# Whole rows of x in one transfer of 1 MB, another split of the ring, and another order of all programs

## The chip, the cores and the metric

The kernel runs on all 8 cores of one Trainium2 chip. The metric is the device time of one launch, that of the slowest core, in microseconds (us). PE is TensorE, DVE is VectorE, ACT is ScalarE, POOL is GpSimd, SP is SyncE (the queue that issues all transfers).

## What is computed

```python
xn = _layernorm(x, axis=-1)                       # x: (2, 2048, 2048) f32
q = jnp.transpose(xn, (2, 0, 1))                  # per position: 2 entries of 2048 channels
scores = jnp.einsum('lnc,lmc->lnm', q, q) / scale # 2 x 2 scores for each position
s = xn + jnp.transpose(jnp.einsum('lnm,lmc->lnc', softmax(scores), q), (1, 2, 0))
base_out = xn @ W_base.T + b_base                 # W_base: (2048, 2048)
weights = sparsemax(xn @ W_router.T + b_router)   # 8 experts of rank 16
g = silu(base_out + sum_e weights_e * (xn @ lora_A_e) @ lora_B_e)
out = x + s * g
```

Two things are computed that have different needs. The product with W_base needs only the core's own rows, the scores of a position need all rows of x.

## The kernel before

A core owns a quarter of the channels and a half of the positions (the columns). x comes to it as 32 tiles of 128 rows by 2048 columns, turned so that its own 8 tiles come first and its own 1024 columns stand first. Tiles 2p and 2p+1 are a pair: the same channels of entry 0 and entry 1.

**What is done with a tile.** `stats` (DVE, L847 and L850) or `row_sums` and `row_squares` (ACT, for tiles 10, 12, 16, 19, 23, 25, 28) take the mean and variance over all 2048 columns; `factors` (POOL, L474 to L493, eight small steps) make the scale from them. The own tiles 0 to 7 are normalised, transposed by PE (L1259) and cut into a high and a low f16 part (`tile_hi` on ACT, `tile_lo` on DVE). For every pair p, the own half of the columns goes on: `entry0` (ACT, L661; for p from 4 on), `products` (DVE, L1009 and L1011, or L1002 and L1004), `diff_squared` (ACT, L666), `fold(r)` (POOL, L504, two additions, for pairs 2r and 2r+1) and `reduce(r)` (PE, L1346), which sums over rows into the bank `red`. After `reduce(7)` come `dots` (PE, L1355) and `weights_of_entries` (DVE, L978 to L994). Only then can the tail begin: for each of 16 output groups f, `put_together` (POOL), `difference`, `half_s` and `times_gate` (DVE, L1017, L1025, L1033), `add_x` (POOL or DVE, L1041), and the store.

**The weights.** W comes in 8 blocks of 128 output columns, each in two halves (`load_w(b, h)`, L289) into two raw buffers. `squares(b, h)` (ACT, L595 and L598), `total(b)` (PE, L1327) and `block_scale(b)` (DVE) make a scale; `weights_hi` (ACT) and `weights_lo` (DVE, L914) make the two f16 parts. `load_w(b, h)` may be issued when `weights_lo(b - 2, h)` is done. `base(f, first, end)` is a piece of the product of output group f with W: three matmuls for each of its k steps (L1383 to L1385). One full group has 16 steps.

**Where x lies.** Slots of 4 KB for each partition: `xo` has 10 for the own halves of the tiles, `xr` has 5 for the rest. Each half comes by a transfer of its own of 512 KB (`load_own(t)`, L275; `load_rest(t)`, L283) with a semaphore of its own. The own half of tile t waits until tile t - 10 is folded (first two of each four) or reduced (last two); the rest of tile t waits until tile t - 5 has its stats or is transposed.

**What sets the order.** Every engine has one program, written out by hand as a list of calls, and runs it in that order; an instruction that waits holds all behind it. SP is such a program too: a load that waits for its slot holds every later load. What the change touches are these five lists, the two load functions, and the functions that name x's buffers or their semaphores (`own_cols`, `rest_cols`, `final`, `row_sums`, `stats`).

Of the kernel before, what the change touches and what calls it, by code (L numbers as in the profile page):

```python
# [15 lines left out]
def build(nc, x_nat, w_t, a_t, r_t, lora_b, bias_t, b_router, x_t, out_t):  # L16
# [24 lines left out]
    XRING, RESTRING, FRING, GRING, WRING, RAWRING, TPBANKS, ZBANKS, BNRING = 10, 5, 8, 12, 3, 2, 3, 3, 4  # L41
# [13 lines left out]
    DVE_NORMS = 2  # L55
    GRAMS = 2
# [3 lines left out]
    with ExitStack() as ctx:  # L60
# [3 lines left out]
        def sem(name):  # L64
            return ctx.enter_context(nc.semaphore(name))
# [9 lines left out]
        xo = sb("xo", [P, XRING, HL])  # L75
        xr = sb("xr", [P, RESTRING, L - HL])
# [66 lines left out]
        s_xr = [sem(f"s_xr{k}") for k in range(RESTRING)]  # L143
# [51 lines left out]
        def own_cols(t):  # L195
            return xo[:, t % XRING, :]

        def rest_cols(t):
            return xr[:, t % RESTRING, :]
# [27 lines left out]
        def final(f):  # L227

            slot = xo[:, f % FRING, :]
            half = f % FRING % 2 * CH  # L230
            return xr[:, f % FRING // 2, half:half + CH], slot[:, 0:CH], slot[:, CH:CH + CH // 2]
# [33 lines left out]
        def _(sp):  # L265
            def load_own(t):
                before = t - XRING
# [7 lines left out]
                sp.dma_start(own_cols(t), x_nat[t][:, 0:HL]).then_inc(s_xo[t % XRING], 16)  # L275

            def load_rest(t):
# [5 lines left out]
                sp.dma_start(rest_cols(t), x_nat[t][:, HL:L]).then_inc(s_xr[t % RESTRING], 16)  # L283
# [50 lines left out]
            load_own(2)  # L334
            load_rest(2)
            load_rest(3)
            load_own(3)
            load_own(4)
            load_vectors()
            load_w(2, 0)  # L340
            load_w(2, 1)
            load_own(5)
            load_b(1)
            load_rest(4)
            load_rest(5)
# [1233 lines left out]
```

## Time and profile before

| | us |
|---|---|
| median of 3 runs | 266.22 |
| lowest and highest run | 263.92, 266.87 |
| the profiled execution itself | 265.18 |
| its span on the slowest core (core 2) | 263.4 |
| spans of the eight cores | 255.7 to 263.4 |

The span goes from the first to the last instruction of a core; the execution's time has 1.8 us around it. All positions below are us from the start of core 2's span. Busy times of PE come from modelled ends, so the timeline's starts are the safer thing to read.

### The profile page before, as it was taken

The numbers are of one execution on the slowest core, as the hardware profiler recorded it, in microseconds if no ns is written. First come the engines' busy times: TensorE is split into PE (matmuls) and PEld (weight loads), VectorE is DVE, ScalarE is ACT, GpSimd is POOL, SyncE is SP. The second block draws the span as 40 slices with busy tenths as digits, with TensorE's granted clock in tenths as the row PEclk, the third lists the DMA queues.
The fourth block names the chain that finished last, engine by engine and source line by source line (L and its number), as shares of the span: only waits on it lengthen the run. The fifth ranks groups of instructions, "written<-read, shape, count | busy, mean of one in ns | idle before, by whom it ended". The sixth has DMA issues, their size and how long they took to land.

```text
span 263.4 us, 4501 instructions; the slowest of 8 cores (255.7 to 263.4 us)
## 1 busy us (share of the span) xinstructions
PE 238.7 (91%) x1567; PEld 140.3 (53%) x1567; DVE 229.0 (87%) x396; ACT 155.4 (59%) x258; POOL 128.2 (49%) x227
## 2 busy tenths in 40 slices
PE   0488899999999999799999999999579999999992
PEld 0267788989785654344434443443234444444681
DVE  0699999999899989879999896949675899999996
ACT  1038399398799996787979788197594410110100
POOL 2330022269404743707851987167485864585740
PEclk9999999999999999999999999999959999999999
DMA  5999999999996999999999867994203013918523
GB/s 97 290 272 332 236 258 272 209 187 326 260 142 130 281 174 289 277 230 300 259 185 278 246 159 208 165 338 177 80 0 99 23 60 73 303 66 254 176 106 122
DMA packets 17302, 52.27 MB, mean 198 GB/s; under 512 B 2176, under 2 KB 2688, under 8 KB 17280
## 3 DMA queue, kind: packets, MB, share of 16 engines
q1 hardware_dynamic: 17280, 51.99, 72.8%
q8 instruction: 13, 0.21, 0.4%
q14 instruction: 9, 0.07, 0.1%
HBM read 47.78 MB, written 4.19 MB: 197 GB/s over the span
## 4 chain that ended last, share of the span: by engine, by line
DVE 51%; DMA 15%; issue 9%; DVEq 8%; ACT 6%; POOL 4%; PE 4%; SPq 1%; POOLq 0%; ACTq 0%
DVE bn L847 13%; DMA xr<-x_nat 13%; DVE xo L1025 8%; DVE yt_lo L924 5%; DVEq L849 4%; DVE xo L1017 4%; DVE w_lo L914 4%; DMA xo<-x_nat 3%; ACT xo L661 2%; DVE xo L1011 2%; DVE xo L1004 2%; DVE mv L850 2%; ACT junk L624 2%; POOL rsq L478 1%; DVE xo L1002 1%
## 5 line engine op out<-in xcount | busy, mean ns | idle before, releaser
L1384 PE MATMUL z<-yt_lo,w_hi 128*128 128x512 f16 (+2 forms) x304 | 103.0, 343 | 0.2 <-issue 0.2
L1383 PE MATMUL z<-yt_hi,w_hi 128*128 128x512 f16 (+2 forms) x304 | 103.1, 344 | 0.0
L1385 PE MATMUL z<-yt_hi,w_lo 128*128 128x512 f16 (+2 forms) x304 | 102.9, 343 | 0.0
L504 POOL TENSOR_TENSOR xo<-xo 128x1024 f32<-128x1024 f32 x16 | 40.1, 2522 | 41.3 <-DVE xo L1011 25.2
L1383 PEld LDWEIGHTS z<-yt_hi,w_hi 128*128 128x128 f16 x304 | 30.5, 100 | 27.8 <-issue 4.6
L1385 PEld LDWEIGHTS z<-yt_hi,w_lo 128*128 128x128 f16 x304 | 30.0, 99 | 26.1 <-issue 1.4
L1384 PEld LDWEIGHTS z<-yt_lo,w_hi 128*128 128x128 f16 x304 | 30.0, 99 | 24.8 <-issue 1.6
L847 DVE BATCH_NORM_STATS2 bn<-xo 128x6 f32<-128x512 f32 x50 | 31.4, 671 | 12.1 <-DMA xo<-x_nat 12.1
L677 ACT ACTIVATE g<-z,bias,unscale 128x512 f32<-128x512 f32 (+1 forms) x16 | 11.8, 756 | 41.4 <-PE z L1395 41.4
L847 DVE BATCH_NORM_STATS2 bn<-xr 128x6 f32<-128x512 f32 x50 | 31.9, 679 | 3.6 <-DMA xr<-x_nat 3.6
L474 POOL TENSOR_SCALAR ve<-mv 128x2 f32<-128x2 f32 (+1 forms) x20 | 8.2, 408 | 52.2 <-DVE mv L850 44.1
L645 ACT ACTIVATE yt_hi<-tp 128x512 f16<-128x512 f32 x32 | 17.4, 591 | 19.2 <-PE tp L1259 19.2
L1279 PE MATMUL hb<-a_hl,yt_hi 128*128 128x272 f16 x128 | 23.3, 279 | 1.3 <-issue 1.1
L1025 DVE SCALAR_TENSOR_TENSOR xo<-xo,hp 128x256 f32<-128x256 f32 x32 | 23.9, 785 | 0.0
L514 POOL TENSOR_TENSOR xo<-yt_hi,yt_lo 128x512 f32<-128x512 f16 x16 | 20.4, 1294 | 6.6 <-PE red L1346 3.4
L914 DVE SCALAR_TENSOR_TENSOR w_lo<-w_raw,scale,w_hi 128x1024 f16<-128x1024 f32 (+1 forms) x20 | 22.2, 1130 | 1.2 <-ACT w_hi L607 1.2
L520 POOL TENSOR_TENSOR xo<-xo,xr 128x512 f32<-128x512 f32 x11 | 16.1, 1467 | 14.4 <-DVE xo L1033 9.0
L1281 PE MATMUL hb<-a_hl,yt_lo 128*128 128x136 f16 x128 | 22.8, 223 | 0.0
L607 ACT ACTIVATE w_hi<-w_raw,scale 128x1024 f16<-128x1024 f32 (+1 forms) x20 | 18.9, 966 | 4.7 <-DVE scale L885 4.6
L924 DVE TENSOR_TENSOR yt_lo<-tp,yt_hi 128x512 f16<-128x512 f32 x32 | 20.3, 676 | 0.0
L666 ACT ACTIVATE xo<-xo 128x1024 f32<-128x1024 f32 x16 | 16.5, 1048 | 5.4 <-DVE xo L1011 5.3
L1009 DVE SCALAR_TENSOR_TENSOR xo<-xo,rstd 128x1024 f32<-128x1024 f32 x12 | 17.1, 1421 | 2.7 <-ACT xo L661 2.7
(145 smaller groups left out, 382.6 us busy)
## 6 DMA issues: line engine op xcount, KB each, us to landing
xo<-x_nat SPq DMA_DIRECT2D x32, 512.0 KB, 10.3
xr<-x_nat SPq DMA_DIRECT2D x32, 512.0 KB, 11.6
w_raw<-w_t SPq DMA_DIRECT2D x16, 512.0 KB, 13.7
xr<-x_t SPq DMA_DIRECT2D x16, 256.0 KB, 4.2
out_t<-xo SPq DMA_DIRECT2D x15, 256.0 KB, 3.0
g<-a_t SPq DMA_DIRECT2D x2, 512.0 KB, 11.6
b_pre<-lora_b SPq DMA_DIRECT2D x1, 320.0 KB, 10.9
out_t<-xo SPq DMA_DIRECT2D x2, 128.0 KB, 1.9
```

Source lines behind the costliest of these rows:

```text
L504: q.tensor_tensor(second, second, first, ALU.add).then_inc(s_fold, 1)
L514: q.tensor_tensor(final(f)[1], yt_hi[:, ob, tokens(tb)], yt_lo[:, ob, tokens(tb)], ALU.add)\
L607: a(w_hi[:, b % WRING, part], w_raw[:, b % RAWRING, part], ACT.Copy, scale=scale[:, 2 + b:3 + b])\
L847: v.bn_stats(bn[:, slot, c, :], chunks(t, CH)[c])
L914: v.scalar_tensor_tensor(out=w_lo[:, b % WRING, part], in0=w_raw[:, b % RAWRING, part], scalar=one, in1=w_hi[:, b % WRING, part], op0=ALU. ...
L924: v.tensor_tensor(yt_lo[part], tp[i % TPBANKS][:, :].rearrange("p (k r) -> p k r", k=4), yt_hi[part], ALU.subtract).then_inc(s_lo, 1)
L1025: v.scalar_tensor_tensor(out=y, in0=d, scalar=hp[:, n * OB + ob:n * OB + ob + 1], in1=y, op0=ALU.mult, op1=ALU.add).then_inc(s_s, 1)
L1279: mm(hb[:, 0:2 * AUG], yt_hi[:, k, t * P:(t + 1) * P], a_hl[:, k, :, :].rearrange("p h r -> p (h r)"), start=(k == 0), stop=False)
L1281: last = mm(hb[:, 0:AUG], yt_lo[:, k, t * P:(t + 1) * P], a_hl[:, k, 0, :], start=False, stop=(k == KB - 1))
L1383: mm(out, w_hi[:, w, ks], yt_hi[:, k, cols], start=(k == 0 and (start == 0 or f == GROUPS - 1)), stop=False)
L1384: mm(out, w_hi[:, w, ks], yt_lo[:, k, cols], start=False, stop=False)
L1385: mm(out, w_lo[:, w, ks], yt_hi[:, k, cols], start=False, stop=False)
```

## The change

1. One buffer `xs` of 15 slots takes the place of `xo` and `xr`: 9 slots for own halves, 6 for the rest. It has the size of the two before.
2. Tiles 0 and 1 still come in two transfers. From tile 2 on `load_tile(t)` fetches both halves by one transfer of 1 MB with one semaphore. It waits for both slots: the own slot of tile t - 9 and the rest slot of tile t - 6. `wait_rest` makes readers of the rest wait for that semaphore.
3. The five programs are in another order.

```diff
-    XRING, RESTRING, ... = 10, 5, ...
+    XRING, RESTRING, ... = 9, 6, ...
...
-        xo = sb("xo", [P, XRING, HL])
-        xr = sb("xr", [P, RESTRING, L - HL])
+        xs = sb("xs", [P, XRING + RESTRING, HL])
...
+        def wait_rest(engine, t):
+            if t < SPLIT:
+                engine.wait_ge(s_xr[t], 16)
+            else:
+                engine.wait_ge(s_xo[t % XRING], 16 * (t // XRING + 1))
...
+            def load_tile(t):
                 before = t - XRING
                 if before >= 0:
                     if before // 2 % 2 == 0:
                         sp.wait_ge(s_fold, 2 * (before // 4) + before % 2 + 1)
                     else:
                         sp.wait_ge(s_red, before // 4 + 1)
                     if before < OWN:
                         sp.wait_ge(s_tp, tp_index(before, NQ - 1) + 1)
-                sp.dma_start(own_cols(t), x_nat[t][:, 0:HL]).then_inc(s_xo[t % XRING], 16)
-
-            def load_rest(t):
                 before = t - RESTRING
                 if 0 <= before < OWN:
                     sp.wait_ge(s_tp, tp_index(before, NQ - 1) + 1)
                 elif before >= 0:
                     wait_stats(sp, before)
-                sp.dma_start(rest_cols(t), x_nat[t][:, HL:L]).then_inc(s_xr[t % RESTRING], 16)
+                first, second = t % XRING, XRING + t % RESTRING
+                sp.dma_start(xs[:, first:second + 1:second - first, :], x_nat[t].rearrange("p (h c) -> p h c", h=2))\
+                    .then_inc(s_xo[t % XRING], 16)
...
@@ SyncE's program, tail
             load_xt(2)
+            load_xt(3)
+            load_xt(4)
+            load_xt(5)
             store(0)
...
-            load_xt(14)
-            load_xt(15)
             store(8)
             store(9)
             store(10)
             store(11)
+            load_xt(14)
+            load_xt(15)
...
@@ GpSimd's program
             factors(4, 1, True)
+            fold(0)
             factors(5, 1, True)
-            fold(0)
...
             pair_factors(9)
+            fold(4)
             pair_factors(10)
             pair_factors(11)
-            fold(4)
             fold(5)
...
@@ ScalarE's program, end of the x stream
             squares(7, 0)
+            squares(7, 1)
             diff_squared(14)
-            squares(7, 1)
+            diff_squared(15)
             weights_hi(6, 0)
-            diff_squared(15)
...
@@ TensorE's program
             lora(4)
-            base(5, 0, 14)
             reduce(3)
-            base(5, 14, 16)
+            base(5, 0, 16)
...
             lora(6)
-            base(7, 0, 10)
-            total(5)
-            base(7, 10, 14)
             reduce(4)
-            base(7, 14, 16)
+            base(7, 0, 2)
+            total(5)
+            base(7, 2, 16)
...
-            base(10, 8, 14)
+            base(10, 8, 12)
             reduce(7)
+            base(10, 12, 14)
+            dots()
             base(10, 14, 16)
-            dots()
             lora(10)
```

On SP, this is what stands before, from the rest of tiles 22 and 23 to that of tile 31 (L283 and L275 are loads of x, L289 of W, here the two halves of block 5):

```order
L283 DMA xr<-x_nat 128x1024 x2
L289 DMA w_raw<-w_t 128x1024
L283 DMA xr<-x_nat 128x1024 x2
L275 DMA xo<-x_nat 128x1024 x2
L289 DMA w_raw<-w_t 128x1024
L283 DMA xr<-x_nat 128x1024 x2
L275 DMA xo<-x_nat 128x1024 x5
L283 DMA xr<-x_nat 128x1024 x3
L275 DMA xo<-x_nat 128x1024
L283 DMA xr<-x_nat 128x1024
```

And this stands there now, from tile 8 on (L295 is a load of x, L302 of W: the two halves of block 4, those of block 5, and the four of blocks 6 and 7):

```order
L295 DMA xs<-x_nat 128x2x1024 x5
L302 DMA w_raw<-w_t 128x1024 x2
L295 DMA xs<-x_nat 128x2x1024 x12
L302 DMA w_raw<-w_t 128x1024 x2
L295 DMA xs<-x_nat 128x2x1024 x7
L302 DMA w_raw<-w_t 128x1024 x4
```

The two halves of block 5 stood apart, with loads of tiles 24 and 25 around them; now they follow each other, after tile 24 and ahead of tiles 25 to 31.

On VectorE, this stands before from the own half of tile 20 on (L847 and L850 are stats, L914 the remainders of W: block 3's two, then block 4's first; L1009 and L1011 are `products`):

```order
L847 BN_STATS bn<-xo 128x6 x2
L914 SCALAR_TENSOR_TENSOR w_lo<-w_raw,scale,w_hi 128x1024
L912 SCALAR_TENSOR_TENSOR b_lo<-b_pre,scale,b_hi 128x128
L914 SCALAR_TENSOR_TENSOR w_lo<-w_raw,scale,w_hi 128x1024
L847 BN_STATS bn<-xr 128x6 x2
L850 BN_AGGR mv<-bn 128x2
L847 BN_STATS bn<-xo 128x6 x2
L847 BN_STATS bn<-xr 128x6 x2
L850 BN_AGGR mv<-bn 128x2
L914 SCALAR_TENSOR_TENSOR w_lo<-w_raw,scale,w_hi 128x1024
```

And this stands there now (L830 and L833 are stats, L897 remainders of W, L992 and L994 `products`):

```order
L897 SCALAR_TENSOR_TENSOR w_lo<-w_raw,scale,w_hi 128x1024
L830 BN_STATS bn<-xs 128x6 x4
L833 BN_AGGR mv<-bn 128x2
L830 BN_STATS bn<-xs 128x6 x2
L992 SCALAR_TENSOR_TENSOR xs<-xs,rstd 128x1024
L994 SCALAR_TENSOR_TENSOR xs<-xs,mr 128x1024
L992 SCALAR_TENSOR_TENSOR xs<-xs,rstd 128x1024
L994 SCALAR_TENSOR_TENSOR xs<-xs,mr 128x1024
L830 BN_STATS bn<-xs 128x6 x2
L833 BN_AGGR mv<-bn 128x2
L830 BN_STATS bn<-xs 128x6 x4
L833 BN_AGGR mv<-bn 128x2
```

`products(8)` and `products(9)` came forward, ahead of the second half of tile 21's stats and of tile 22's; the second remainder of block 3 (the L897 that follows the last row above) went behind them.

## Rows read from the trace of the kernel before

**Rows 1.** The page, part 1: busy us (share of the span) and instructions.

```profile
PE 238.7 (91%) x1567; PEld 140.3 (53%) x1567; DVE 229.0 (87%) x396; ACT 155.4 (59%) x258; POOL 128.2 (49%) x227
```

**Rows 2.** Timeline of TensorE: start us, us, engine, line, operation, [idle before <-releaser].

```profile
111.71 0.85 PE L1335 MATMUL tp<-ident,h_raw 128*128 128x128 f32 x4 [1.37 <-DVE h_raw L964]
...
187.54 0.38 PE L1384 MATMUL z<-yt_lo,w_hi 128*128 128x512 f16 x1
187.76 0.38 PE L1385 MATMUL z<-yt_hi,w_lo 128*128 128x512 f16 x1
192.38 0.56 PE L1327 MATMUL hb<-ssq,ones 128*128 128x3 f32 x2 [4.24 <-ACT junk_b L598]
...
199.56 1.06 PE L1346 MATMUL red<-xo,ones 128*32 128x512 f32 x8
```

**Rows 3.** The chain that ended last, from 150 to 203 us: start us, us, what.

```profile
159.72 14.70 DMA xr<-x_nat
...
182.31 0.28 DVE mv L850
...
187.72 0.02 ACT xo L661
```

**Rows 4.** Timelines of VectorE, ScalarE and GpSimd: the last fold and what it needs.

```profile
190.35 1.28 DVE L1011 SCALAR_TENSOR_TENSOR xo<-xo,mr 128x1024 f32<-128x1024 f32 x1
...
193.32 1.04 ACT L666 ACTIVATE xo<-xo 128x1024 f32<-128x1024 f32 x1
...
194.44 2.92 POOL L504 TENSOR_TENSOR xo<-xo 128x1024 f32<-128x1024 f32 x1 [0.37 <-ACT xo L666]
```

**Rows 5.** Two loads of x by line: the issue, and its time to landing.

```profile
L275 SPq DMA_DIRECT2D xo<-x_nat x1: 328/328/328, 150.6 to 150.6; - x1
...
DMA to landing us min/median/max: 3.5/3.5/3.5
...
L283 SPq DMA_DIRECT2D xr<-x_nat x1: 450/450/450, 162.1 to 162.1; - x1
...
DMA to landing us min/median/max: 16.1/16.1/16.1
```

**Rows 6.** Timeline of SyncE's issues: weight block 5's second half, and x after it.

```profile
135.18 0.72 SPq L289 DMA_DIRECT2D w_raw<-w_t  x1
...
150.64 0.33 SPq L275 DMA_DIRECT2D xo<-x_nat  x1
```

**Rows 7.** Timeline of VectorE around the second remainder of weight block 3.

```profile
127.87 1.28 DVE L914 SCALAR_TENSOR_TENSOR w_lo<-w_raw,scale,w_hi 128x1024 f16<-128x1024 f32 x1
...
137.11 1.22 DVE L1009 SCALAR_TENSOR_TENSOR xo<-xo,rstd 128x1024 f32<-128x1024 f32 x1
```

**Rows 8.** Windows: us, busy us (x instructions) of each engine, PEclk, DMA share, GB/s.

```profile
10.00:60.00 50.00, 46.00 (x482) 40.13 (x483) 46.52 (x98) 31.31 (x52) 14.73 (x49) 1.00 0.97 258
60.00:110.00 50.00, 50.00 (x373) 32.64 (x371) 46.70 (x98) 43.50 (x77) 25.69 (x51) 1.00 0.91 230
110.00:150.00 40.00, 38.63 (x186) 17.24 (x183) 36.23 (x59) 33.84 (x56) 20.23 (x39) 1.00 0.96 253
...
157.00:178.00 21.00, 21.00 (x100) 9.08 (x99) 15.17 (x24) 13.82 (x23) 11.33 (x20) 1.00 0.87 231
...
190.00:200.00 10.00, 7.62 (x24) 2.97 (x28) 8.30 (x14) 8.17 (x12) 5.28 (x2) 0.66 0.00 0
```

**Rows 9.** The load of the rest of tile 2, and VectorE's first use of the tile.

```profile
L283 SPq DMA_DIRECT2D xr<-x_nat x1: 643/643/643, 9.7 to 9.7; - x1
...
DMA to landing us min/median/max: 19.6/19.6/19.6
...
29.50 1.28 DVE L847 BATCH_NORM_STATS2 bn<-xo 128x6 f32<-128x512 f32 x2
```

**Rows 10.** The end: TensorE's last product, VectorE's last addition.

```profile
258.00 0.27 PE L1395 MATMUL tp<-hwt_hi,b_lo 128*128 128x256 f16 x1
...
260.12 0.75 DVE L1041 TENSOR_TENSOR xo<-xo,xr 128x256 f32<-128x256 f32 x2
```

More of the change, by code:

```diff
@@ L142, in build @@
         s_xo = [sem(f"s_xo{k}") for k in range(XRING)]
-        s_xr = [sem(f"s_xr{k}") for k in range(RESTRING)]
+        s_xr = [sem(f"s_xr{k}") for k in range(SPLIT)]
         s_a = [sem(f"s_a{j}") for j in range(2)]
@@ L404, in _ @@
+            load_tile(28)
+            load_tile(29)
+            load_tile(30)
+            load_tile(31)
             load_w(6, 0)
@@ L413, in _ @@
             store(2)
-            load_xt(3)
-            load_xt(4)
-            load_xt(5)
+            store(3)
+            store(4)
+            store(5)
             load_xt(6)
@@ L419, in _ @@
             load_xt(8)
+            store(6)
+            store(7)
             load_xt(9)
-            store(3)
-            store(4)
-            store(5)
             load_xt(10)
@@ L533, in _ @@
             pair_factors(5)
+            fold(2)
             pair_factors(6)
-            fold(2)
             pair_factors(7)
@@ L723, in _ @@
             hidden_out(2)
+            diff_squared(0)
+            diff_squared(1)
             tile_hi(4, 0)
             tile_hi(4, 1)
+            weights_hi(2, 0)
+            hidden_out(3)
             tile_hi(4, 2)
-            diff_squared(0)
-            diff_squared(1)
             normalise(5)
@@ L809, in _ @@
             squares(6, 0)
-            gate(7)
+            gate(8)
             entry0(14)
@@ L1076, in _ @@
             weights_lo(1, 1)
-            weights_lo(1, 2)
             stats(3, 1)
-            stats(4, 0)
+            products(0)
             tile_lo(2, 0)
@@ L1115, in _ @@
             tile_lo(6, 3)
+            products(2)
+            products(3)
+            tile_lo(7, 0)
+            tile_lo(7, 1)
+            stats(8, 0)
             weights_lo(2, 1)
-            tile_lo(7, 0)
-            products(3)
-            stats(8, 0)
             stats(8, 1)
@@ L1137, in _ @@
             mix(1)
+            products(6)
             mixed_lo(1)
-            products(6)
-            block_scale(4)
             products(7)
@@ L1166, in _ @@
             stats(27, 1)
+            block_scale(5)
+            weights_lo(5, 0)
+            products(12)
+            weights_lo(5, 1)
+            products(13)
             stats(29, 0)
-            products(12)
-            products(13)
             stats(29, 1)
@@ L1205, in _ @@
             difference(7)
-            weights_lo(7, 1)
             times_gate(6)
@@ L1209, in _ @@
             difference(8)
+            weights_lo(7, 1)
             times_gate(7)
@@ L1473, in _ @@
             transposes(7, 3)
-            base(2, 4, 8)
             hidden(6)
-            base(2, 8, 10)
+            base(2, 4, 14)
+            reduce(1)
+            base(2, 14, 16)
             total(3)
-            base(2, 10, 16)
-            reduce(1)
             lora(2)
+            base(3, 0, 8)
             hidden(7)
-            base(3, 0, 16)
+            base(3, 8, 16)
             base(4, 0, 2)
```

306 lines of the change are left out of this document (133 added, 173 removed).

## The prediction, made blind

> **What bounds the kernel now.** I read the page first: PE is busy for 238.7 of 263.4 us and DVE for 229.0 [rows 1], so two engines could be the bound. Then the timeline of PE, for where it stands still. It waits for its first tile, and from then on it goes from one product to the next (two of 512 columns start 0.22 us apart, 187.54 and 187.76) with only two stops that matter [rows 2]. At 111.71 it has waited 1.37 us for the router's weights on DVE. At 192.38 it has waited 4.24 us for ACT's sum of squares of weight block 7, which `total(7)` needs. After this second stop it is slow: the granted clock from 190 to 200 us averages 0.66 of full [rows 8], where 1.00 is the 2.4 GHz level and the halved one is 1.2 GHz. Between the end of the stop and `reduce(7)` at 199.56 [rows 2] stand 18 products, which take 199.56 - 192.79 = 6.8 us and at 0.22 us each would take 3.9: 2.9 us lost. The first stop, of 1.4 us, cost no clock: 1.00 for 110 to 150 us [rows 8]. So PE has 4.24 + 2.9 + 1.37 = 8.5 us to give, and nothing else after its start.
>
> Third, the chain, for why ACT was late [rows 3]. Read backwards: ACT's `entry0(15)` ran at 187.72, for which POOL's eight small steps took 187.7 - 182.6 = 5.1 us after DVE's last stats (182.31), and ahead of these stands a wait of 14.70 us for a transfer of x. The last half tile was issued at 162.1 and took 16.1 us to land [rows 5]: all of x is there at 178.2 us. That landing, which I call L, is the number that everything hangs on: what PE waits for at 188 and what DVE needs to begin its tail (`reduce(7)`, `dots`) both follow it.
>
> The tail has little to give. PE's last product starts at 258.00, DVE's last addition at 260.12 [rows 10]. Adding the gate on ACT and DVE's last multiplications, PE could have ended about 0.6 us later without moving the end. An earlier end needs both engines earlier.
>
> **From L to the last fold, before and after.** `products(15)` on DVE ends at 190.35 + 1.28 = 191.6; its `diff_squared(15)` on ACT starts only at 193.32, as squares, `diff_squared(14)` and one `weights_hi` stand ahead; the last fold on POOL runs from 194.44 to 197.4 [rows 4]. That is 19.2 us behind L. The new order puts `weights_hi(6, 0)` behind `diff_squared(15)`, worth about 1.0 us (the ACT operation of 128x1024 beside it takes 1.04), so the fold ends at L + 18.2.
>
> **From the fold to the end.** PE's own position for `reduce(7)` comes from 199.56: less 8.5 if no stop is left, less 6 x 0.22 = 1.3 as it now stands two k steps further forward in `base(10)`: 189.8. It runs at the later of 189.8 and L + 18.2. DVE's tail moves with it. PE's end moves by -8.5, plus what it waits at `reduce(7)`, plus up to 2.9 if the wait is long enough to cost the clock (1.4 us was not, 4.2 us was). So the new L decides all.
>
> **What the new L is.** I work it out at the one place where SP is held and DMA runs dry before: after the loads of tile 27's rest nothing is issued until 150.64 [rows 6], when `fold(4)`'s first addition frees a slot; it had stood behind `factors` of tile 23 on POOL.
>
> - `fold(4)` goes ahead of those `factors`, and `products(8)` and `(9)` ahead of other DVE work. This takes the fold off SP's path: it would be done by about 141, and tiles 25 and 26 need no more.
> - The new holder is `load_w(5, 1)`. Before, it was issued at 135.18 [rows 6], the remainder `weights_lo(3, 1)` that it needs having started at 127.87 and ended at 129.1. Now that remainder stands behind the stats from 129.1 to 137.11 (less one remainder of 1.1 us in between, so 6.9 us) and two `products` (4 operations of about 1.25 us, 5.0 us) [rows 7]. It would end at 129.1 + 11.9 = 141.0. DVE should get there sooner, as its idle time before that point, about 2 us (the router's wait among it), goes when loads land earlier: I take 139, with 136 and 141 as ends. All seven tiles behind it on SP wait for this.
> - Then 0.52 MB of weights and 7 tiles of 1.05 MB, 7.9 MB in all, have to come. The rates with a filled queue are 258, 230, 253 and 231 GB/s [rows 8]; I take 240, so 32.8 us. A lone transfer of 0.52 MB takes 3.5 us [rows 5] where 2.2 is its share of that rate, so add some 2 us for a queue that starts nearly empty. L = 139 + 32.8 + 2 = 174. Ends: 136 + 30.5 + 1 = 167.5, and 141 + 7.9 MB at a rate of 200 (below any of the four, for gaps between the loads) 39 + 2 = 182.
> - The other holders on SP come earlier than that: tiles 27 and 28 need `reduce(4)`, which PE now reaches 14 k steps (9 us) earlier, at about 147 less what it gained; 29 and 30 need `fold(5)`; 31 needs `reduce(5)`, at about 158. At the rate above tile 31's turn comes at 170, so none of these holds the stream, if the folds are in time. A `reduce` that is early for its fold stops PE, which is the price of these moves: 0 to 2 us each, and I take 0.
>
> With L = 174 the fold ends at 192.2, `reduce(7)` waits 2.4 us and runs 7.4 us earlier. PE's end moves by -8.5 + 2.4 = -6.1, and since PE had 0.6 us in hand and DVE moves by more, the end moves by -6.5 (I round within 0.2).
>
> **The rest of the change.** Whole tiles land later than their first halves. It matters where an engine waits for a half: tile 2's rest landed at 9.7 + 19.6 = 29.3, its first user on DVE started at 29.50 [rows 9], so 0; bounds 0 to +1. The two small vector loads move behind block 2 and delay tile 5 by their issue, some 5 us, on a tile that lands well ahead of its use: 0. Half as many issues on SP: 0, as SP waits for slots, not for its own work. The ring: own halves are held from landing to `fold`, so 9 instead of 10 costs a tile of look-ahead, 6 instead of 5 gives one for the rest; that is in the holders above. In the tail `load_xt(3)` to `(5)` come before the stores, and POOL no longer waits for them, off the path: 0. The last two `load_xt` now wait for store 11; the addition that they feed is about 6 us behind that store and they need some 4: 0, with +2 as the bound. Sum -6.5: 265.2 for the profiled execution becomes 258.7; the median stands 1.0 above that execution, so 259.7.
>
> **Where the Trainium skill would have it otherwise.** What the rows say of size: with loads queued behind each other 230 to 258 GB/s pass whatever the form [rows 8], and only a lone one pays its latency [rows 5], so 1 MB in one piece should bring nothing by itself. The Trainium skill, "DMA: Bandwidth & Descriptors", section Bandwidth, asks for transfers of at least 1 MiB to get over three quarters of the peak. By that rule the doubled transfers would raise the rate while they last and lead to the first rival. The trace speaks against the rule wherever the queue is full, and for it only at the dry places.
>
> **Rivals.**
>
> 1. *The stream runs ahead.* L is 171 or less: the rate is 258 GB/s or the remainder comes at 136. For it: the last load's slot is free at 158. Then no stop is left on PE: -8.5 and the 0.6 in hand: -9.1, so 257.1; not more, as PE's work ends it.
> 2. *What the fold gives, the weight load takes.* L = 178, as before. PE is at 189.8 and waits 6.4 us until 196.2, and the clock falls: -8.5 + 6.4 + 2.9 = +0.8, less the 0.6: the median stays at about 266.4. At L = 177 it is 265.4.
> 3. *Slower: `load_w(5, 1)` holds seven tiles.* The remainder ends at 141 and the stream runs at 200 GB/s, since each tile now needs two slots at once and the queue is never deep: L = 182. `reduce(7)` runs at 200.2, PE has waited 10.4 us: -8.5 + 10.4 + 2.9 - 0.6 = +4.2, so 270.4. It gets slower than before from L = 177.8 on.
>
> **Numbers.** Forecast (L from 171.5 to 176) 0.42, first rival 0.20, second 0.20, third 0.18. A measurement of this kernel can tell about 1%, or 2.7 us: below 263.6 is faster, above 268.9 slower. Faster: nearly all of the forecast, the first rival and a little of the second, 0.62. Slower: most of the third, 0.15. Same: 0.23. The range goes from 254 (the first rival, and some 3 us for runs that differ by as much as these did) to 268.5: what is left out is most of the third rival and little below.
>
> **What would show it.** Right: the last landing of x at 172 to 176; `load_w(5, 1)` issued at 137 to 141 with the tiles close behind; no wait of PE for `junk_b` before `total(7)`, and one of 1 to 4 us at `reduce(7)` for a fold; PEclk 1.00 or one short dip; router wait gone. Wrong: tiles 25 to 31 issued one by one with gaps, a PE wait at `reduce(3)` or `reduce(4)`, DVE waiting for whole tiles before 100 us, or an addition of the tail that waits for `x_t`.

## The result: half a per cent, not two

| | before | changed kernel |
|---|---|---|
| median of its runs, us | 266.03 (20 runs, fastest 263.92) | 264.71 (20 runs, fastest 263.83) |
| span of the slowest core in the profiled run, us | 263.4 | 262.7 |

The ratio is 0.9957, 95% interval 0.9939 to 0.9975: 0.4% faster, inside what I had called no change. The forecast was 259.7 us. Ratios here and below are those of undisturbed runs alone; a run of this kernel can fall into a slower state with one die at a lower clock, and where the kernel before was only caught in that state beside an experiment, no ratio is given.

**The landing came as forecast.** Timeline of SP, changed kernel, core 5 (start us, time of issue), and the load of tile 31 by its line:

```profile
143.67 0.33 SPq L302 DMA_DIRECT2D w_raw<-w_t  x1
144.12 1.20 SPq L295 DMA_DIRECT2D xs<-x_nat  x2
...
164.42 0.54 SPq L295 DMA_DIRECT2D xs<-x_nat  x1
```

```profile
DMA to landing us min/median/max: 9.9/9.9/9.9
```

`load_w(5, 1)` goes out at 143.7, the last tile at 164.4, and it is there at 164.4 + 9.9 = 174.3 us. This is L; before it was 178.2 [rows 5].

**The last stats did not.** Timeline of DVE, changed kernel:

```profile
167.53 1.28 DVE L897 SCALAR_TENSOR_TENSOR w_lo<-w_raw,scale,w_hi 128x1024 f16<-128x1024 f32 x1 [1.27 <-ACT w_hi L590]
168.74 1.28 DVE L992 SCALAR_TENSOR_TENSOR xs<-xs,rstd 128x1024 f32<-128x1024 f32 x1
...
174.11 1.28 DVE L994 SCALAR_TENSOR_TENSOR xs<-xs,mr 128x1024 f32<-128x1024 f32 x1
175.31 2.47 DVE L830 BATCH_NORM_STATS2 bn<-xs 128x6 f32<-128x512 f32 x4
...
183.17 0.26 DVE L833 BATCH_NORM_AGGREGATE mv<-bn 128x2 f32<-128x24 f32 x1
...
190.67 1.28 DVE L994 SCALAR_TENSOR_TENSOR xs<-xs,mr 128x1024 f32<-128x1024 f32 x1
```

and of POOL, the last fold:

```profile
192.03 4.68 POOL L487 TENSOR_TENSOR xs<-xs 128x1024 f32<-128x1024 f32 x2 [4.03 <-DVE xs L994]
```

When tile 31 lands, DVE is still in `products(13)`; it then does the stats of 29, 30 and 31 in a row and ends them at 183.43. That is L + 9.1, where before it was 182.31 + 0.28 = 182.6 [rows 3], L + 4.4. The load came 3.9 us earlier and the last stats 0.8 us later.

Nor did they hang on L before the change. DVE in the kernel before:

```profile
174.44 1.28 DVE L847 BATCH_NORM_STATS2 bn<-xr 128x6 f32<-128x512 f32 x2 [3.31 <-DMA xr<-x_nat]
...
180.97 1.27 DVE L847 BATCH_NORM_STATS2 bn<-xr 128x6 f32<-128x512 f32 x2
```

The transfer that DVE waits for last lands at 159.72 + 14.70 = 174.4 [rows 3]: it is the rest of tile 29. The rest of tile 31, there at 178.2, is read at 180.97, 2.8 us later.

**PE's long stop is gone, and yet PE gained little.** PE at `total(7)` and `reduce(7)` in the timeline of the changed kernel, and its last product by its line (duration, first and last start), against a wait of 4.24 us, 199.56 and 258.00 before [rows 2, 10]:

```profile
192.69 0.35 PE L1310 MATMUL hb<-ssq,ones 128*128 128x3 f32 x2 [1.09 <-DVE scale L868]
195.59 2.24 PE L1329 MATMUL red<-xs,ones 128*32 128x512 f32 x8
```

```profile
L1378 PE MATMUL tp<-hwt_hi,b_lo x1: 272/272/272, 256.5 to 256.5; 128*128 128x256 f16 x1
```

`reduce(7)` begins 4.0 us earlier. In its 2.24 us lies a wait for the second fold, so it ends at 197.8, against 200.6 [rows 2]: 2.8 us. PE's clock stays at 1.00 in 190 to 200 us, where it was 0.66 [rows 8]. But the last product is only 1.5 us earlier. Where PE stood ahead of its stops is seen by a product in the middle, the last of `lora(6)`, which both orders run behind `base(6)`. Kernel before:

```profile
145.65 0.38 PE L1395 MATMUL z<-hwt_hi,b_lo 128*128 128x512 f16 x1
```

and changed kernel:

```profile
149.44 0.38 PE L1378 MATMUL z<-hwt_hi,b_lo 128*128 128x512 f16 x1
```

PE is 3.8 us late there. From there to the end it takes 256.50 - 149.44 = 107.1 us and took 112.4: it gains 5.3 us, where my sum had 4.24 + 2.9 - 2.4 = 4.7 behind that place. The first product starts at 11.65 against 10.47 us, 1.2 of the 3.8. That PE is late here need not cost anything at the end; the experiments below tell.

**DVE's tail starts where it did.** Timeline of DVE, changed kernel:

```profile
194.81 2.98 DVE L897 SCALAR_TENSOR_TENSOR w_lo<-w_raw,scale,w_hi 128x1024 f16<-128x1024 f32 x1 [1.05 <-ACT w_hi L590]
...
197.99 4.27 DVE L897 SCALAR_TENSOR_TENSOR w_lo<-w_raw,scale,w_hi 128x1024 f16<-128x1024 f32 x2
202.17 0.16 DVE L961 TENSOR_SCALAR dsb<-tp 128x16 f32<-128x16 f32 x1
...
259.42 0.74 DVE L1024 TENSOR_TENSOR xs<-xs 128x256 f32<-128x256 f32 x2
```

`weights_of_entries` (L961) begins at 202.17, and there is no wait ahead of it (before it had waited 2.59 us for PE there): DVE was busy with three `weights_lo`. From it to the end of the last addition are 260.16 - 202.17 = 58.0 us, nearly all of it busy. The last addition is 0.70 us earlier than before [rows 10], and so is the end of the span. Windows of DVE's busy time show the trade as a whole. Kernel before, then the changed one:

```profile
110.00:160.00 50.00, 45.64 (x72) 1.00 0.88 234
160.00:205.00 45.00, 32.36 (x48) 0.92 0.54 154
```

```profile
110.00:160.00 50.00, 41.95 (x75) 1.00 0.78 255
160.00:205.00 45.00, 37.48 (x59) 1.00 0.52 161
```

Idle time in the second stretch fell from 12.6 to 7.5 us (no wait for x any more), in the first it rose from 4.4 to 8.1. Six of these are one stop.

**The new stop.** The chain of waits of the changed kernel, with what ACT and DVE wait for in it:

```profile
142.45 1.21 DVE w_lo L897
143.67 0.33 SPq L302
144.12 6.91 DMA xs<-x_nat
151.02 0.29 ACT junk_b L581 x2
151.32 1.14 ACT xs L644
152.48 1.28 DVE xs L992
```

From the timelines of ACT and DVE:

```profile
149.88 1.06 ACT L578 ACTIVATE junk<-w_raw 128x1024 bf16<-128x1024 f32 x1 [3.45 <-DMA w_raw<-w_t]
...
152.48 1.28 DVE L992 SCALAR_TENSOR_TENSOR xs<-xs,rstd 128x1024 f32<-128x1024 f32 x1 [6.18 <-ACT xs L644]
```

`weights_lo(3, 1)` ends, frees SP for `load_w(5, 1)`, ACT waits 3.45 us for it in `squares(5, 1)`, with `entry0(10)` (L644) behind, and DVE waits 6.18 us for `entry0(10)`. (The chain names a transfer of x, landing at 151.0; ACT's wait had ended at 149.88, when the weights were there, 6.2 us after their issue at 143.67.) Behind 151 us no transfer stands in the chain at all: DVE carries the backlog from there, which is why L no longer counts.

### The profile page after: what moved, and what is told of

Read it like the earlier page. It is cut to its first block, busy times and chain, and to the rows that moved or that the text cites. A ratio compares the mean times of both kernels' runs of the same rounds, so it can differ in the third digit from the quotient of the medians.

```text
span 262.7 us, 4470 instructions; the slowest of 8 cores (257.0 to 262.7 us)
## 1 busy us (share of the span) xinstructions
PE 238.3 (91%) x1567; PEld 139.5 (53%) x1567; DVE 226.6 (86%) x396; ACT 155.8 (59%) x258; POOL 130.3 (50%) x227
## 4 chain that ended last, share of the span: by engine, by line
DVE 53%; DMA 12%; DVEq 11%; issue 10%; POOL 7%; ACT 5%; PE 1%; SPq 0%; ACTq 0%; POOLq 0%
DMA xs<-x_nat 12%; DVE bn L830 11%; DVE xs L1008 9%; DVE w_lo L897 6%; DVE xs L994 5%; DVE yt_lo L907 4%; DVEq L832 3%; DVEq L993 3%; DVE xs L1000 3%; POOL xs L487 2%; DVE xs L992 2%; DVE mv L833 2%; DVE xs L987 1%; ACT junk L578 1%; DVE xs L1024 1%
## 5 line engine op out<-in xcount | busy, mean ns | idle before, releaser
L830 DVE BATCH_NORM_STATS2 bn<-xs 128x6 f32<-128x512 f32 x100 | 61.7, 672 | 11.1 <-DMA xs<-x_nat 11.1
L487 POOL TENSOR_TENSOR xs<-xs 128x1024 f32<-128x1024 f32 x16 | 37.9, 2383 | 49.3 <-DVE xs L994 34.6
L457 POOL TENSOR_SCALAR ve<-mv 128x2 f32<-128x2 f32 (+1 forms) x20 | 5.7, 284 | 44.2 <-DVE mv L833 43.4
L1008 DVE SCALAR_TENSOR_TENSOR xs<-xs,hp 128x256 f32<-128x256 f32 x32 | 26.8, 877 | 0.0
L897 DVE SCALAR_TENSOR_TENSOR w_lo<-w_raw,scale,w_hi 128x1024 f16<-128x1024 f32 (+1 forms) x20 | 24.4, 1238 | 2.3 <-ACT w_hi L590 2.3
L503 POOL TENSOR_TENSOR xs<-xs 128x512 f32<-128x512 f32 x11 | 17.4, 1578 | 16.8 <-DVE xs L1016 14.9
L992 DVE SCALAR_TENSOR_TENSOR xs<-xs,rstd 128x1024 f32<-128x1024 f32 x12 | 15.3, 1278 | 9.4 <-ACT xs L644 9.4
L497 POOL TENSOR_TENSOR xs<-yt_hi,yt_lo 128x512 f32<-128x512 f16 x16 | 21.9, 1396 | 1.2 <-PE red L1329 1.2
L1242 PE MATMUL tp<-ident,xs 128*128 128x128 f32 x128 | 18.8, 283 | 2.6 <-DVE yt_lo L907 1.4
L644 ACT ACTIVATE xs<-xs,off,rstd 128x1024 f32<-128x1024 f32 x12 | 14.7, 1236 | 10.6 <-POOL off L476 10.6
## 6 DMA issues: line engine op xcount, KB each, us to landing
w_raw<-w_t SPq DMA_DIRECT2D x16, 512.0 KB, 11.5
xs<-x_t SPq DMA_DIRECT2D x16, 256.0 KB, 4.1
out_t<-xs SPq DMA_DIRECT2D x15, 256.0 KB, 2.3
```

The lines of the kernel that those rows point to most:

```text
L487: q.tensor_tensor(second, second, first, ALU.add).then_inc(s_fold, 1)
L497: q.tensor_tensor(final(f)[1], yt_hi[:, ob, tokens(tb)], yt_lo[:, ob, tokens(tb)], ALU.add)\
L830: v.bn_stats(bn[:, slot, c, :], chunks(t, CH)[c])
L897: v.scalar_tensor_tensor(out=w_lo[:, b % WRING, part], in0=w_raw[:, b % RAWRING, part], scalar=one, in1=w_hi[:, b % WRING, part], op0=ALU. ...
L992: v.scalar_tensor_tensor(out=x1, in0=x1, scalar=rstd[:, one], in1=x0, op0=ALU.mult, op1=ALU.subtract)
L1008: v.scalar_tensor_tensor(out=y, in0=d, scalar=hp[:, n * OB + ob:n * OB + ob + 1], in1=y, op0=ALU.mult, op1=ALU.add).then_inc(s_s, 1)
```

## The experiments

My theory (A): what stands ahead on DVE, begun by the late `load_w(5, 1)`, decides, not L; DVE's tail is full and PE stands close behind it. Added to it (F): the new orders of the first 100 us lost PE what the last fold gave. The rivals are named in each expectation. The runs bear A out where they test the late load and L; of F they show that the front costs time, but not that it costs it on PE.

| run | ratio (95%) | span | PE, `lora(6)` | last x | last stats | DVE, L961 | PE last |
|---|---|---|---|---|---|---|---|
| before | 1 | 263.4 | 145.7 | 178.2 | 182.6 | 202.5 | 258.0 |
| changed kernel | 0.9957 (0.9939 to 0.9975) | 262.7 | 149.4 | 174.3 | 183.4 | 202.2 | 256.5 |
| split | 0.992 (0.9882 to 0.9958) | 262.3 | 148.3 | 174.3 | 183.1 | 201.8 | 256.2 |
| transfer_only | 1.0262 (1.0202 to 1.0321) | 269.8 | 145.0 | 180.6 | 189.6 | 208.1 | 263.6 |
| orders_only | 1.0166 (1.01 to 1.0231) | 267.3 | 154.0 | 182.3 | 188.2 | 206.9 | 261.2 |
| entry_first | 1.0075 (1.0048 to 1.0102) | 264.6 | 148.8 | 177.3 | 183.5 | 203.2 | 260.0 |
| front_before | 0.9863 (0.9827 to 0.9898) | 260.3 | 146.5 | 172.1 | 181.1 | 199.8 | 254.1 |
| wlo_in_tail | 0.9948 (0.9922 to 0.9975) | 262.2 | 148.4 | 173.3 | 182.6 | 198.9 | 255.7 |
| wlo31_early | 0.9861 (0.982 to 0.9902) | 260.1 | 148.3 | 171.5 | 180.7 | 199.5 | 253.8 |
| tail_light | 0.9882 (0.9847 to 0.9916) | 260.9 | 149.2 | 174.0 | 183.3 | 202.0 | 256.3 |
| x31_late | none (264.20 us) | 262.6 | 150.9 | 177.4 | 183.4 | 202.1 | 256.4 |
| stats_first | none (269.62 us) | 267.7 | 148.3 | 173.4 | 177.0 | 206.2 | 263.0 |
| both_again | 0.9799 (0.9762 to 0.9836) | 258.9 | 147.3 | 170.0 | 179.7 | 198.4 | 252.8 |

Positions are those of each run's slowest core, in us (the first product of PE, in which runs differ by up to a microsecond, is part of them). "both", the first run of the last kernel, is told with it below.

**One distance holds still.** DVE starts `products(10)`, where its new stop ends, at 152.48 us in the changed kernel, and the span ends at 262.7: 110.2 us later. The same distance, each time on the slowest core, lies between 110.1 and 110.3 us in split (152.16), orders_only (157.23), front_before (150.15), wlo31_early (149.77), x31_late (152.42), both (147.80) and both_again (148.74). On core 0 of the changed kernel, which ends 5.7 us ahead of core 5, it is 110.2 as well (146.82 to 257.0). In all seven runs and the changed kernel's slowest core the last stats end 30.9 to 31.0 us behind that start, and PE's last product starts 73.1 us behind the last stats. Over them the last x moves from 169.3 to 182.3 and PE's `lora(6)` from 146.3 to 154.0, and neither leaves a trace in the distance. So with this order of DVE's work, and with PE not stopped behind it, the end is settled when `products(10)` starts. Edits behind it change the distance: it is 108.6 in tail_light, 110.5 in wlo_in_tail, and 116.5 in stats_first, where PE stops.

**The transfer alone, the orders alone, and the same in halves.** split has the line of `load_tile` as two:

```diff
-sp.dma_start(xs[:, first:second + 1:second - first, :], x_nat[t].rearrange("p (h c) -> p h c", h=2))\
-    .then_inc(s_xo[t % XRING], 16)
+sp.dma_start(own_cols(t), x_nat[t][:, 0:HL]).then_inc(s_xo[t % XRING], 16)
+sp.dma_start(rest_cols(t), x_nat[t][:, HL:L]).then_inc(s_xr[t % RESTRING], 16)
```

> Every order, the ring of 9 and 6 slots and each wait of the changed kernel stay; only each 1 MB transfer becomes two of 0.5 MB (own half, then rest) with a semaphore each, so stats of a half can start before the other half is there. Theory A (orders and waits carry the change, not the size of a transfer): last landing of x within 1 us of 174.3, DVE's stop before products(10) still some 6 us, ratio to the kernel before 0.993 to 0.999. Rival C (the 1 MB form itself costs, because a tile is read only when whole, or gains, because of fewer descriptors): ratio off from the changed kernel's 0.9957 by more than 0.005, below it in the first case, above it in the second.

Measured 0.992, a little below theory A's band and short of rival C's 0.005, with the last x to the tenth where it was and DVE's stop at 6.93 us. Its interval overlaps that of the changed kernel. So 1 MB in one piece gained nothing; that the halves gain some tenths of a per cent is not excluded.

> SP's program, the ring and the 1 MB transfers of the changed kernel, with the four other engines' programs in the order of the kernel before. Theory A (the earlier end of the loads is real, but what an engine has ahead of the last tiles decides): last landing of x within 2 us of 174, last stats nearer to it than the 9.1 us of the changed kernel, time within 1% of the kernel before (0.990 to 1.005). Rival D (the orders of the other engines were needed to feed these loads; with the old ones tiles come in an order that DVE does not expect): slower than before, ratio 1.005 to 1.03, with stops of DVE over 12 us in 60 to 160.

1.0262: inside rival D's band, near its upper end, though DVE's idle time in 60 to 160 us is 10.8 us and not over 12. Theory A's band and its last landing near 174 (measured 180.6) missed. PE has the early place of before (145.0), but SP shows the old orders holding the new loads:

```profile
133.64 2.32 SPq L302 DMA_DIRECT2D w_raw<-w_t  x2
152.62 12.83 SPq L295 DMA_DIRECT2D xs<-x_nat  x6
```

Nothing is issued between, where the changed kernel issues four tiles. PE then stops for the sums of squares of three weight blocks:

```profile
155.13 0.59 PE L1310 MATMUL hb<-ssq,ones 128*128 128x3 f32 x2 [3.25 <-ACT junk_b L581]
192.03 0.39 PE L1310 MATMUL hb<-ssq,ones 128*128 128x3 f32 x2 [1.53 <-ACT junk_b L581]
199.37 0.56 PE L1310 MATMUL hb<-ssq,ones 128*128 128x3 f32 x2 [4.35 <-ACT junk_b L581]
```

> SP's program, the ring of 10 and 5 and the half-tile transfers of the kernel before, with PE, ACT, DVE and POOL in the order of the changed kernel. Theory A: the last landing stays at 177 to 179 on the slow cores, and with w_lo(5,*) and products(12), (13) ahead of the last stats nothing gets earlier: ratio 0.998 to 1.015. Rival B (the whole gain of 0.43% comes from the new orders): ratio 0.993 to 0.998, as the changed kernel.

1.0166: slower than both kernels, and a little beyond my band. `load_w(5, 1)` is issued at 148.3 us there and DVE's stop before `products(10)` is 6.29 us. So neither half of the change is a gain by itself: each order was slower with the other kernel's loads.

**Is it the late weight load?** Two edits against the same stop. The first, entry_first, on ACT:

```diff
+entry0(10)
+entry0(11)
 squares(5, 0)
 squares(5, 1)
-entry0(10)
-entry0(11)
```

> The changed kernel with one edit: ACT runs entry0(10) and entry0(11) ahead of squares(5,0) and squares(5,1), so that they no longer stand behind the wait for w_raw(5,1), which lands at 149.9 us on the slowest core. Theory A (that late load, issued 143.7, holds ACT 3.45 us and through it DVE 6.2 us before products(10), and DVE carries this backlog to the last stats): DVE's stop before products(10) falls from 6.2 to under 3 us, last stats from 183.4 to 179 to 181, last reduction from 197.2 to 193 to 195; the end moves by 1 to 3 us, ratio to the kernel before 0.985 to 0.992. Rival B (the tail, DVE without a gap and PE behind it, decides whatever comes ahead): the last reduction may move, the end does not, ratio 0.994 to 0.998.

Neither came true: 1.0075, slower. DVE's stop did fall, to two of 2.18 us, but `entry0(11)` had to wait for POOL's factors until 151.45, so `squares(5, 1)` ran 4 us later than in the changed kernel, and PE stopped for it where it had not before:

```profile
155.31 0.59 PE L1310 MATMUL hb<-ssq,ones 128*128 128x3 f32 x2 [3.72 <-ACT junk_b L581]
```

```profile
150.00:160.00 10.00, 6.28 (x23) 0.69 0.97 315
```

(the second is the window around it: PE busy 6.28 of 10 us, clock 0.69). The edit took the wait from DVE and gave it to PE. The second, wlo31_early, goes to the cause on DVE:

```diff
+weights_lo(3, 1)
 products(8)
 products(9)
 stats(21, 1)
 stats(22, 0)
 stats(22, 1)
-weights_lo(3, 1)
```

> The changed kernel with w_lo(3,1) on DVE ahead of products(8), (9), stats(21,1) and (22), so that the load of w_raw(5,1) which waits for it is issued at 132 to 137 us and not 143.7. Theory A (this load's lateness is behind ACT's 3.45 us wait and DVE's 6.2 us stop before products(10)): squares(5,1) wait for no transfer, DVE's stop before products(10) falls to 2 to 4 us (POOL's factors are then what is late), products(11), last stats and last reduction come 2 us earlier each, the end 0.5 to 1.5 us earlier, ratio 0.988 to 0.994. Rival B (the end hangs on work, not on this stop): the stop goes and the ratio stays 0.994 to 0.998. Rival H (each local edit puts the orders out of step): ratio above 1.0.

0.9861, better than theory A's band: about 1% less than the changed kernel's 0.9957, from one line. SP and DVE:

```profile
133.11 0.33 SPq L302 DMA_DIRECT2D w_raw<-w_t  x1
...
149.77 1.29 DVE L992 SCALAR_TENSOR_TENSOR xs<-xs,rstd 128x1024 f32<-128x1024 f32 x1 [4.28 <-ACT xs L644]
```

Load 10.6 us earlier, stop 1.9 us shorter, last stats, `weights_of_entries` and the end each 2.6 or 2.7 us earlier. The stop of 4.28 that remains is above the band I gave.

**The front.** front_before keeps the changed loads and everything from `mix(1)` on, and runs what comes ahead in the old order on PE, ACT, DVE and POOL. On POOL, the shortest of the four lists, that reads:

```diff
-fold(0)
 factors(5, 1, True)
+fold(0)
 factors(6, 1, True)
...
-fold(2)
 pair_factors(6)
+fold(2)
```

> The changed kernel's loads, and its orders from about 110 us on (behind mix(1) and the last transposes); PE, ACT, DVE and POOL run what comes before that in the order of the kernel before. Theory F (the new order of the first 100 us lost PE what the last fold gave back: lora(6) starts at 149.4 us in the changed kernel against 145.7 before, and 145.0 in the run with the old orders and the new loads): lora(6) at 145 to 147, PE's last product 2 to 4 us earlier than 256.5 on the slowest core, the end 1 to 3 us earlier, ratio to the kernel before 0.983 to 0.991. Rival G (DVE's tail decides by itself, and PE's place does not matter): PE's last product moves, last stats and weights_of_entries do not, ratio 0.994 to 0.998. Rival H (the old front leaves ACT, DVE and the loads out of step with the new rest, as in both runs that mixed the two): ratio above 1.0.

0.9863, inside theory F's band: `lora(6)` at 146.48 and the last product 2.4 us earlier, in the low part of the 2 to 4 us that it gave. But the last stats and `weights_of_entries` come 2.3 and 2.4 us earlier too, and the gain is there before either. DVE:

```profile
150.15 1.29 DVE L992 SCALAR_TENSOR_TENSOR xs<-xs,rstd 128x1024 f32<-128x1024 f32 x1 [6.77 <-ACT xs L644]
```

With the old front DVE comes earlier to `weights_lo(3, 1)`, so `load_w(5, 1)` goes out at 140.75 and not 143.67, and `products(10)` starts 2.3 us earlier; from there the distance to the end is that of the changed kernel. The stop itself is still there (6.8 us). What the new front lost can be seen on both engines. Kernel before, then the changed one (the first busy time is PE's, the third DVE's):

```profile
12.00:60.00 48.00, 44.47 (x476) 38.99 (x475) 45.42 (x96) 31.31 (x52) 13.51 (x45) 1.00 0.96 253
60.00:110.00 50.00, 50.00 (x373) 32.64 (x371) 46.70 (x98) 43.50 (x77) 25.69 (x51) 1.00 0.91 230
```

```profile
12.00:60.00 48.00, 43.43 (x451) 37.29 (x449) 43.90 (x94) 31.29 (x51) 16.41 (x41) 1.00 0.92 279
60.00:110.00 50.00, 49.41 (x379) 33.38 (x377) 45.40 (x88) 42.94 (x75) 22.15 (x51) 1.00 0.64 196
```

PE's busy time is 1.0 and 0.6 us less, DVE's 1.5 and 1.3 us. The end follows DVE's loss; that PE's costs anything by itself is not shown.

**What L is worth.** x31_late issues `load_w(6, 0)` and `load_w(6, 1)` ahead of `load_tile(31)`.

> The changed kernel with the two transfers of w_raw(6,*) issued ahead of x tile 31, so that 1 MB stands before that tile in the queue and the last landing of x comes 2 to 5 us later. Theory A (in the changed kernel DVE reaches the stats of tile 31 at 180.7 us, 6.4 us after the tile is there, because of the work ahead of it; the landing has that much in hand): last landing 176.5 to 179.5, last stats still at 183 to 184 on the slowest cores, last reduction within 0.5 us of 197.2, ratio to the kernel before 0.993 to 0.999. Rival P (the step of my forecast: last stats and last fold follow the last landing by a fixed 18.2 us): last reduction 2 to 5 us later, ratio 1.002 to 1.015.

SP, DVE:

```profile
163.01 1.20 SPq L302 DMA_DIRECT2D w_raw<-w_t  x2
165.85 0.55 SPq L295 DMA_DIRECT2D xs<-x_nat  x1
...
180.62 2.41 DVE L830 BATCH_NORM_STATS2 bn<-xs 128x6 f32<-128x512 f32 x4
183.10 0.26 DVE L833 BATCH_NORM_AGGREGATE mv<-bn 128x2 f32<-128x24 f32 x1
```

Tile 31 lands at 165.85 + 11.5 = 177.4, 3.1 us later than in the changed kernel; its stats start at 180.62 against 180.69, and its span is 262.6 us against 262.7. Its four runs (263.85 to 264.49 us) stand at the changed kernel's 264.71, but were taken at another time. By the rows of the changed kernel L had 180.69 - 174.3 = 6.4 us in hand, and 3.1 of them were tried. This is the step of the forecast, tested alone, and it fails.

**More of DVE's order.** stats_first puts the last stats ahead:

```diff
 weights_lo(5, 0)
-products(12)
+stats(29, 0)
+stats(29, 1)
 weights_lo(5, 1)
-products(13)
-stats(29, 0)
-stats(29, 1)
 stats(30, 0)
 stats(30, 1)
 stats(31, 0)
 stats(31, 1)
+products(12)
+products(13)
```

with POOL's and ACT's lists as the expectation says.

> The changed kernel with DVE's stats of tiles 29, 30 and 31 ahead of products(12) and (13); POOL's factors(14) and (15) ahead of fold(6), ACT's row_sums(28) ahead of entry0(13) and diff_squared(12) and (13) behind entry0(15), so that nothing between holds the last pairs. Theory A (the 9.1 us from the last landing to the last stats are work that stands ahead, 5.1 us of it these products): last stats at 178 to 180, last landing unchanged at 173 to 175, last reduction 194 to 196, weights_of_entries 1 to 3 us earlier, and the end 0.5 to 1.5 us earlier since PE's last product stays at 255.5 to 256.5, ratio 0.989 to 0.994. Rival B (the same work comes later instead, so products(15) end at 192 as before): last stats earlier, last reduction and end unchanged, ratio 0.994 to 0.998. Rival H (fold(6) behind factors(15) and ACT's new order make a longer chain): last reduction after 198, ratio above 0.999.

Rival H, by the positions. The last stats did come at 177.0, 6.4 us earlier, and the end came 5 us later. `fold(6)` behind the factors runs from 186.9 on; `reduce(6)` stands early on PE and stops it:

```profile
189.29 1.92 PE L1329 MATMUL red<-xs,ones 128*32 128x512 f32 x4 [4.00 <-POOL xs L487]
192.59 1.92 PE L1329 MATMUL red<-xs,ones 128*32 128x512 f32 x4 [1.38 <-POOL xs L487]
```

and the products behind it run at a low clock (0.57 in 190 to 200 us), as they did before the change (0.66). So this run cannot say what earlier stats would give with `reduce(6)` further back; that was not tried.

**The tail.** wlo_in_tail moves `weights_lo(6, 1)` and `weights_lo(7, 0)` behind `half_s(2)` and `half_s(4)`:

> The changed kernel with w_lo(6,1) and w_lo(7,0) moved on DVE from ahead of weights_of_entries to behind half_s(2) and half_s(4), where w_lo(7,1) is too. Theory A (reduce(7) was 2.8 us earlier but these products kept weights_of_entries at 202.2 us; behind it DVE has 57.9 us of work without a gap): weights_of_entries starts at 198 to 200, 2 to 4 us earlier, but the moved products then lengthen the tail by about the same 2.5 to 4 us, so DVE's last add stays within 1 us of 260.2, ratio 0.993 to 0.999. Rival B (the start of weights_of_entries decides the end): end 2 to 4 us earlier, ratio 0.980 to 0.989.

`weights_of_entries` begins at 198.91, 3.3 us earlier; the last addition at 258.86, 0.56 us earlier; 0.9948. The start of the tail is worth little by itself, as the same work only stands elsewhere in it. tail_light leaves out three quarters of `half_s` for the first 12 groups:

```diff
 for n, y in enumerate(entries(final(f)[1])):
+    if f < 12:
+        d, y = d[:, :, 0:P // 4], y[:, :, 0:P // 4]
     v.scalar_tensor_tensor(out=y, in0=d, scalar=hp[...], in1=y, op0=ALU.mult, op1=ALU.add)
```

> The changed kernel in which half_s of the first 12 groups handles a quarter of its columns; the rest of that step is left out. DVE's tail, 57.9 us from weights_of_entries to the last add without a gap, gets some 15 us shorter. Theory A (PE's last product at 256.5 us stands just behind DVE: what follows it takes about 2.2 us, so DVE decides by only some 1.5 us): the end moves 1 to 2 us earlier and stays there, span 260.5 to 261.7 for the slowest core, ratio 0.988 to 0.993. Rival G (DVE alone decides, PE has time in hand): end 3 us earlier or more, ratio under 0.985.

0.9882 and 260.9 us. Now DVE waits for PE's last group, at the very end:

```profile
257.30 0.43 DVE L1018 SCALAR_TENSOR_TENSOR xs<-xs,g 128x256 f32<-128x256 f32 x1 [3.05 <-ACT g L660]
257.64 0.75 DVE L1026 TENSOR_TENSOR xs<-xs 128x256 f32<-128x256 f32 x2
```

An end 1.8 us earlier is all that a lighter DVE gets; from there PE holds. Both engines have to come earlier, as the forecast said [rows 10].

**Both gains together.** The edits of front_before and wlo31_early in one kernel.

> The two edits that gained most, together: the old order of the first 110 us with the new loads, and w_lo(3,1) ahead of products(8). Each alone gave 0.986 to the kernel before, where the changed kernel has 0.9957. Theory A+F (they take away different stops: the first PE's loss of 3 to 4 us before lora(6), the second DVE's wait for w_raw(5,1) before products(10)): lora(6) at 145 to 146, DVE's stop before products(10) under 5 us, PE's last product 252 to 253.5 and weights_of_entries 197 to 198.5 on the slowest core, ratio 0.976 to 0.983. Rival S (both move the same thing, the slow cores' place in the loads, and one is enough; the slowest core then sits at the 257 us of the fast cores' order of work): ratio 0.984 to 0.988.

Here the slowest core's span is 258.0 us and the median 259.81; for the ratio it was run again:

> The kernel with both edits once more, since no undisturbed run of the kernel before stood beside it the first time (258.0 us on its slowest core, median time 259.81). Theory A+F (the two edits take away different stops): ratio to the kernel before 0.976 to 0.983, slowest core 257.5 to 258.5. Rival S (one of the two is enough): ratio 0.984 to 0.988, slowest core 259.5 to 260.5.

0.9799 (0.9762 to 0.9836). The two gains one by one, 0.0094 and 0.0096 off the changed kernel's 0.9957, would make 0.977, which lies inside the interval: they add up, as far as it can tell. Rival S's band begins at 0.984, just outside. Two positions missed: the slowest core of the profiled run is at 258.9 us, where A+F had 258.5 at most (the other undisturbed runs: 257.9 to 258.6), and `lora(6)` is at 147.3, in the first run at 146.3, where 145 to 146 was expected. The stop before `products(10)` is 4.26 us. This version beats both kernels; it is where the forecast had put the changed kernel (259.7), with the change's loads, the old front and one line moved.

## Why the prediction was wrong, step by step

- *The last landing at 174.* Measured 174.3, by luck: two errors cancel. `load_w(5, 1)` went out at 143.7, not 139, and beyond my late end of 141. Ahead of it on DVE stand six halves of stats, where the stretch that I took over from before has five (the own half of tile 20 moved behind as well, 1.2 us), and DVE did not come to that place 2 us sooner: `weights_lo(3, 0)` ends 0.7 us later than before. The 7.9 MB (it and the seven tiles) came in 174.3 - 143.7 = 30.6 us, 258 GB/s, not 240 with 2 us added. I had counted nothing on ACT or DVE for that late load: its price was read on SP alone. It is the new stop of 6.18 us, and wlo31_early shows that an earlier load is worth 1%.
- *"That landing ... is the number that everything hangs on", the fold at L + 18.2.* This is the step that failed. The fold ended at 192.03 + 4.68 = 196.7, L + 22.4. I took the distance from L to the last stats (4.4 us before) as fixed, though DVE's new list has two products, two `weights_lo` and three stats in a row ahead of the end of the last stats, all shown by the order. The rows of before said it already: the wait of 14.70 us in the chain is for the rest of tile 29, and tile 31 lay there 2.8 us before it was read. x31_late moves L by 3.1 us and nothing follows. What the end does follow is the start of `products(10)` on DVE, 110.2 us ahead of it.
- *PE's stops.* Right: 4.24 became 1.09, the clock stayed at 1.00, the router's wait ahead of the `h_raw` transposes is 0.2 us. From `lora(6)` on PE gained 5.3 us, where 4.7 of the 6.1 forecast fall; the rest, the router's wait, was to be gained ahead of it, and there PE lost 3.8.
- *"The rest of the change" at nothing.* Wrong. I had looked at half tiles and at SP, not at the order of the first 100 us. front_before undoes that order on PE, ACT, DVE and POOL at once, and has 0.9863 where the changed kernel has 0.9957. PE is 3.8 us late at `lora(6)` (1.2 of it by its first product), DVE does 2.8 us less between 12 and 110 us, and what reaches the end is DVE's part, 2.3 us at `products(10)`. Which of the moved pieces does it was not taken apart.
- *"DVE's tail moves with it".* Wrong: `reduce(7)` ended 2.8 us earlier and `weights_of_entries` began 0.3 us earlier, with `weights_lo(6, 0)` to `(7, 0)` ahead of it, 7.3 us where three at full speed are 3.8. An earlier start with the same work put behind it gives 0.56 us (wlo_in_tail); when all of DVE's work comes earlier, as in wlo31_early, start and end move together, by 2.7 us.
- *The first rival* (the stream ahead, 257.1) had a last landing of 171 or less and would have failed by the same step. *The second* came near the time with the wrong cause; *the third* named the holder, `load_w(5, 1)`, and the wrong victim: it hurt ACT and DVE, not the seven tiles.
- *The size of a transfer.* That 1 MB in one piece brings nothing by itself is what split shows. The Trainium skill, "DMA: Bandwidth & Descriptors", section Bandwidth, would have it faster; the same loads in halves gave 0.992 against 0.9957, intervals overlapping, and the same last landing.

## What to carry to other kernels

Before moving a landing through a chain, list what stands between it and its reader on that engine in the new order: with 6 us of other work ahead, a transfer that is 3.9 us earlier is worth nothing. In a chain, check which transfer a wait is for before taking it for the last one. Look over several runs for a distance that holds still, as that from `products(10)` to the end, and then for the loss ahead of its start. When a hand-written order moves a weight load, follow its readers on every engine, not only the queue that issues it. Where two engines both run nearly full to the end, count each one's whole work and stops from the start, and expect the smaller of the two gains.

## What was not expected of the hardware

- *Neighbouring cores.* Of each pair 0 and 1, 2 and 3, 4 and 5, 6 and 7 one core was slower, in most undisturbed runs by several us (in one of the kernel before the cores of two pairs differ by 0.1 us only), and which one changes from run to run. In the changed kernel, where the gap is 4.9 to 5.4 us, on four of the eight:

```profile
core 4: 257.3 us, clock 0.999
core 5: 262.7 us, clock 0.999
core 6: 257.2 us, clock 0.997
core 7: 262.3 us, clock 0.997
```

  Tile 31 lands at 168.8 to 169.7 us on the four cores that end first and at 173.4 to 174.3 on the other four. In the profiled run with both edits the gap shrinks to 1.5 to 2.4 us (256.0 to 256.5 against 257.7 to 258.9). The Trainium skill, "HBM Reference", section Specifications (TRN2), says that the two cores of a pair share a memory domain and its bandwidth. An uneven share would fit these gaps, but no run here had one core of a pair idle, so the cause is not shown. The gap is there by `products(10)` (146.82 us on core 0, 151.73 on core 1). The metric is always that of a slower one.
- *VectorE beside GpSimd.* `weights_lo` of one half takes 1.28 us at 167.53 and 2.98 us at 194.81, where POOL's fold runs beside it, and a step of POOL's factors 1.28 at 185.62, beside `products(14)` on DVE, where others take 0.20. The Trainium skill, "SBUF — State Buffer", section Who interferes with whom, has a VectorE instruction with two inputs in SBUF contend with GpSimd's reads; these rows agree.
- *The clock.* Behind a stop of 3.72 us (entry_first) the granted clock of its 10 us fell to 0.69, behind one of 4.00 us (stats_first) that of the next 10 us to 0.57; around one of 1.09 us in the changed kernel it stayed at 1.00. Before the change the stop of 4.24 us cost 2.9 us more by the clock. So in this kernel one late semaphore of some 4 us costs PE its wait and more than half as much again, and one of 1 us only its wait.
